# A two-layer graph kernel on one core: one operand moved to PSUM, a normalization split and placed later, other banks

## What was changed

The vb tile, the second operand of the att operation, goes to PSUM banks 6 and 7 instead of SBUF from the second pair on. DVE now takes den(1) to den(5), the first half of o_norm, den(6), the second half, den(7). On ACT both x_hi tiles go ahead of the agg tiles; on POOL x_lo goes ahead of o_power (the root for o), and h_lo waits for the fourth t_lo. The x products use four banks first, so four of them go ahead of the transposed additions, and the norm's rows go behind the sixth. v and o change banks to fit.

```diff
-        o_bank = (0, 1, 4, 5)
-        v_bank = (2, 0, 1, 3)
+        o_bank = (2, 0, 4, 5)
+        v_bank = (1, 2, 0, 3)
-            return bank[late[k % 4] if p < 0 else k % 3]
+            return bank[late[k % 4] if p < 0 else (0, 1, 2, 3, 0, 1, 2, 0)[k]]
-            return 7, (4 if pair < 2 else 2)
+            return 7, (4 if pair < 2 else 1)
+        def vb_of(pair, g):
+            return vb[:, g % 2, :] if pair == 0 else bank[6 + g % 2][:]
...
-                    if p > 0 and l0 and g == 2:
+                    if p > 0 and l0 and g == 1:
                         pe.wait_ge(s["t_done"], 2 * q + 2)
-                    if p > 0 and g < 2:
-                        pe.wait_ge(s["o_done"], 4 * p - 3 + g)
+                    if p > 0 and g == 0:
+                        pe.wait_ge(s["o_done"], 4 * p - 2)
...
                         if l0:
-                            pe.wait_ge(s["t_done"], 2 * q + 2)
+                            pe.wait_ge(s["att_done"], 8 * q + 8)
...
                     pe.wait_ge(s["r_l_done"], p + 1)
-                    if l0:
+                    if new:
+                        pe.wait_ge(s["xw_lo_done"], 8 * r + 4)
+                    elif l0:
                         pe.wait_ge(s["relu_done"], 4 * q + 4)
...
-                    if k < 3:
+                    if k < 4:
                         pe.wait_ge(s["relu_done"], 4 * q + k + 1)
                     else:
-                        pe.wait_ge(s["xw_lo_done"], 8 * r + k - 2)
+                        pe.wait_ge(s["xw_lo_done"], 8 * r + (1, 2, 3, 5)[k - 4])
...
                 if new:
-                    for k in range(3):
+                    for k in range(4):
                         wx_product(k)
                 add_transposed(0)
                 add_transposed(1)
+                if new:
+                    wx_product(4)
+                    wx_product(5)
                 norm_rows()
-                if new:
-                    for k in range(3, 6):
-                        wx_product(k)
-                else:
+                if not new:
                     v_product(0)
...
-                act.activation(vb[:, g % 2, :], b_row[:, j, :], ACT.Copy, scale=v_col[:, j, n:n + 1])\
+                act.activation(vb_of(q, g), b_row[:, j, :], ACT.Copy, scale=v_col[:, j, n:n + 1])\
...
                     z_hi_tile(7)
+                    if new:
+                        x_hi_tile(0)
+                        x_hi_tile(1)
                     for k in range(8):
                         agg_tile(q, k)
-                        if new and k in (1, 3):
-                            x_hi_tile(k // 2)
...
-                                         in1=vb[:, g % 2, :], op0=ALU.mult, op1=ALU.max)\
+                                         in1=vb_of(q, g), op0=ALU.mult, op1=ALU.max)\
...
                     den(q, 0)
                     o_stats()
-                    den(q, 1)
-                    den(q, 2)
-                    den(q, 3)
-                    o_norms()
-                    for k in range(4, 8):
+                    for k in range(1, 6):
                         den(q, k)
+                    if p > 0:
+                        o_norm(p - 1, 0)
+                    den(q, 6)
+                    if p > 0:
+                        o_norm(p - 1, 1)
+                    den(q, 7)
...
-                if p >= 1:
-                    o_power(p - 1)
                 if new:
                     wait(pool, s["wx_mm"], 8 * r)
                     for j in range(0 if at(p, -2) else 2):
                         pool.wait_ge(s["x_hi_done"], 2 * r + j + 1)
                         pool.tensor_tensor(x_lo[:, j], x_in[:, j], x_hi[:, j], ALU.subtract)\
                             .then_inc(s["x_lo_done"], 1)
+                if p >= 1:
+                    o_power(p - 1)
...
                     if l0:
+                        pool.wait_ge(s["t_lo_done"], 4 * p + 4)
                         for k in range(4):
                             h_lo_tile(q, k)
```

More of the change, by code:

```diff
@@ L729, in step @@
                 if new:
-                    for k in range(3):
+                    for k in range(4):
                         xw_hi_tile(p, k)
                 if new:
-                    for k in range(3, 6):
+                    for k in range(4, 6):
                         xw_hi_tile(p, k)
```

## The computation

```python
# layer 0: x (32, 256, 512), adj (256, 256); NEG_SLOPE = 0.01
q, k = einsum('c,bcn->bn', wq, x), einsum('c,bcn->bn', wk, x)
scores = leaky(q[:, None, :] + k[:, :, None])
agg = einsum('bcn,bmn->bcm', x, softmax(scores, -1))
x = layernorm(x + relu(einsum('oc,bcm->bom', adj, agg) + bm))
# layer 1: the nodes are the 256 rows of x, D = 512
z_l, z_g, v = x @ W_lang.T, x @ W_grav.T, x @ W_V.T
A_l = relu(cosine(z_l, z_l)) * not_eye
A_g = exp(-dist2(z_g) / (2 sigma^2)) * not_eye
K = w * rownorm(A_l * adj) + (1 - w) * rownorm(A_g * adj)
return layernorm(x + (K @ v) @ W_O.T)
```

## The kernel as it stood

| | |
|---|---|
| median of 3 runs | 1140.22 us (1139.4 to 1140.89) |
| profiled execution | 1140.47 us, span 1138.7 us |
| granted TensorE clock, mean | 0.975 |
| busy PE / PEld / DVE / ACT / POOL | 92% / 62% / 80% / 58% / 36% |
| chain that ended last | PE 36%, DVE 32%, issue 14%, ACT 9% |
| ACT agg_t waiting for DVE den_inv | 106.1 us in 52 waits |

### Profiler output for the unedited kernel

The page is one execution under the profiler, slowest core; times in us unless marked ns, Lnnn a source line. Parts: engine busy times, 40 slices in busy tenths (PEclk is TensorE's granted clock), DMA queues, the critical chain, the costliest instruction groups (busy, mean ns, idle before and its releaser), DMA issues.

```text
span 1138.7 us, 19658 instructions
## 1 busy us (share of the span) xinstructions
PE 1050.9 (92%) x7189; PEld 703.3 (62%) x7189; DVE 916.0 (80%) x2318; ACT 660.0 (58%) x1267; POOL 411.2 (36%) x340
## 2 busy tenths in 40 slices
PE   7888998989899898998989899898989989899996
PEld 5565757475575756657575575747657575665663
DVE  5776989878788887888878798887878788787856
ACT  2657575656656565565656657565665656556522
POOL 0325345251533515253251534415153351523300
PEclk9999999999999999999999999999999999999998
DMA  7020404113140221403114140311404013030211
GB/s 277 1 75 1 112 1 107 43 38 111 38 112 1 64 86 38 111 5 109 37 38 112 38 112 1 104 45 38 111 34 115 1 55 95 37 75 11 65 37 38
DMA packets 85232, 72.05 MB, mean 63 GB/s; under 512 B 64144, under 2 KB 64656, under 8 KB 83088
## 3 DMA queue, kind: packets, MB, share of 16 engines
q1 hardware_dynamic: 85136, 70.79, 21.0%
HBM read 21.50 MB, written 16.78 MB: 34 GB/s over the span
## 4 chain that ended last, share of the span: by engine, by line
PE 36%; DVE 32%; issue 14%; ACT 9%; POOL 1%; ACTq 0%; POOLq 0%; DVEq 0%
PE bank L250 10%; PE bank L251 10%; PE bank L252 10%; DVE att L933 8%; DVE o L891 4%; DVE h L963 4%; PE bank L334 4%; DVE t_lo L1064 3%; DVE o_stat L877 3%; ACT z_hi L651 3%; DVE z_lo L1038 2%; ACT vb L574 2%; DVE xw_lo L905 2%; DVE a_l L1097 2%; DVE neg_gs L1081 1%
## 5 line engine op out<-in xcount | busy, mean ns | idle before, releaser
L1282 POOL TENSOR_TENSOR att_lo<-att,att_hi 128x512 f16<-128x512 f32 x128 | 160.9, 1262 | 464.4 <-ACT att_hi L580 460.3
L250 PE MATMUL bank<-xw_hi,att_hi 128*128 128x257 f16 x512 | 140.5, 274 | 12.2 <-ACT agg_t L599 8.5
L250 PE MATMUL bank<-ht_hi,z_hi 128*128 128x256 f16 x512 | 144.3, 282 | 0.0
L251 PE MATMUL bank<-ht_lo,z_hi 128*128 128x256 f16 x512 | 143.9, 281 | 0.0
L252 PE MATMUL bank<-ht_hi,z_lo 128*128 128x256 f16 x512 | 143.3, 280 | 0.0
L933 DVE SCALAR_TENSOR_TENSOR att<-a_row,u_col,vb 128x512 f32<-128x512 f32 x128 | 136.9, 1079 | 5.1 <-ACT vb L574 2.6
L252 PE MATMUL bank<-xw_hi,att_lo 128*128 128x257 f16 x512 | 139.5, 272 | 0.0
L251 PE MATMUL bank<-xw_lo,att_hi 128*128 128x257 f16 x512 | 139.2, 272 | 0.0
L1038 DVE TENSOR_TENSOR z_lo<-bank,z_hi 128x512 f16<-128x512 f32 x128 | 87.9, 687 | 51.3 <-ACT z_hi L651 51.3
L599 ACT ACTIVATE agg_t<-bank,den_inv 128x256 f32<-128x256 f32 x128 | 53.9, 473 | 106.1 <-DVE den_inv L898 106.1
L580 ACT ACTIVATE att_hi<-att 128x512 f16<-128x512 f32 x128 | 80.1, 626 | 56.0 <-DVE att L933 52.5
(11 more groups left out here) (175 smaller groups left out, 2752.9 us busy)
## 6 DMA issues: line engine op xcount, KB each, us to landing
x_in<-in_x SPq DMA_DIRECT2D x16, 1024.0 KB, 5.3
x_res<-x_in SPq DMA_DIRECT2D x16, 1024.0 KB, 5.1
out_y<-o SPq DMA_DIRECT2D x32, 512.0 KB, 2.8
agg_t<-in_wl SPq DMA_DIRECT2D x4, 256.0 KB, 3.3
y<-in_wg SPq DMA_DIRECT2D x1, 1024.0 KB, 9.5
o<-in_wv SPq DMA_DIRECT2D x1, 1024.0 KB, 11.7
h<-in_woT SPq DMA_DIRECT2D x1, 1024.0 KB, 13.8
att<-in_adjT SPq DMA_DIRECT2D x1, 256.0 KB, 3.9
```

What stands on the lines that cost most here:

```text
L250: pe.matmul(dst, ah, bh, start=(i == 0 and first), stop=False, skip_group_check=skip)
L251: pe.matmul(dst, ah, bl, start=False, stop=False, skip_group_check=skip)
L1282: pool.tensor_tensor(att_lo[:, n[0], n[1], :], att[:, g % 2, :], att_hi[:, n[0], n[1], :], ALU.subtract).then_inc(s["att_lo_done"], 1)
```

## A guess before measuring

TensorE was taken to bound the 68.0 us step; 2.73 us idle, about 1.7 us slow clock, about 0.6 us and some 0.5 us sum to 5.5 us, 77 us over fourteen steps: 1063 us, range 1047 to 1092.

## Timing with the edit

Change in run time: -7.0%.

The changed kernel takes 1060.74 us (median of 4 runs, 1059.83 to 1061.64) against 1140.1 us before; the ratio is 0.9304, with a 95% interval of 0.9288 to 0.932. The profiled execution has a span of 1058.4 us and a mean granted clock of 0.994.

What follows compares the result with a forecast made beforehand.

Steps and rivals of the forecast that it cites:

- The hole is o_norm stretched by POOL, with the last dens behind it: Before the agg transposes: TensorE idles 2.73 us because DVE's o_norm takes 5.53 us beside POOL's x_lo, delaying the last dens.
- Den(4) and den(5) first, o_norm later: On DVE: den(4) and den(5) go first, den(6) and den(7) come about when their products end, transposes follow at once.
- att at 0.74 us instead of 1.66 us with vb in PSUM: DVE's att beside POOL: one large SBUF operand left, 0.74 us instead of 1.66 us; z_lo, den(0), statistics some 2 us sooner.
- 2.73 us of idle and about 1.7 us of slow clock in a step: TensorE at the agg transposes: saves 2.73 us idle before them and about 1.7 us from clock 0.66 over five microseconds after.
- Idle in the attention products, about 0.6 us: TensorE's attention products: most of their 0.8 us of idle goes, about 0.6 us a step.
- Some 0.5 us around the x products: TensorE's x products: four banks replacing three save some 0.5 us a step.
- The sum: Whole step: the savings add to 5.5 us, in fourteen steps (p = 1 to 14) 77 us, giving 1063 us.
- DVE gives up about 5 us of stretched work: DVE in each step: it loses about 5 us of stretched work and so follows TensorE's shorter step.
- The named danger: Root for o behind x_lo on POOL (4.55 us): o_norm waits, den(6) and den(7) come 1 us later, 1154 us; slower 0.04.

## Afterwards

### Why the prediction was right

The forecast was 1063 us, with 1047 to 1092 as its range; the kernel takes 1060.74 us.

The main cause is a hole of 2.7 us in TensorE's work, in front of the agg transposes, and the slower clock behind it. The hole opens because GpSimd makes x_lo while VectorE (DVE) makes o_norm, which stretches o_norm and delays the last dens, the reciprocals that the agg tiles wait for. GpSimd's att_lo beside DVE's att makes the hole deeper and costs time in the attention products ahead of it. With vb in PSUM and the orders alone, the rest of the change left out, the kernel takes 1065.55 us; with only the rest it takes 1134.16 us, against 1140 us before.

1. "The hole is o_norm stretched by POOL, with the last dens behind it": right. The four operations took 5.53 us beside x_lo and take 1.99 us with x_lo ahead of them. With only the orders on POOL and ACT put back, the half of o_norm beside x_lo took 2.83 us and the half behind it 0.98 us; the kernel took 1077.12 us. The kernel before held the control as well. In its last attention stage no x products are left to make, so there is no x_lo; with vb in SBUF and DVE's old order, o_norm takes 1.92 us there and the transposes do not wait, while the 13 stages with x_lo beside o_norm all have a hole of 2.62 to 2.73 us:

```profile
1050.61 1.92 DVE L891 TENSOR_SCALAR o<-o,o_mv,o_rstd 128x512 f32<-128x512 f32 x4 [1.22 <-POOL o_rstd L1273]
...
1053.89 2.03 PE L334 MATMUL bank<-ident,agg_t 128*128 128x128 f32 x16
```

The Trainium skill says in its page GPSIMD Engine Reference, section Specifications, that the SBUF interfaces are shared with VectorE, with contention for DVE instructions in a 2-port perf mode or with two SBUF inputs. The traces here agree that GpSimd slows o_norm, with 1.4 us against 0.5 us for one operation; that o_norm runs in such a mode no run here shows.

2. "Den(4) and den(5) first, o_norm later": the place on DVE was not needed. With DVE's order alone put back the kernel took 1060.84 us, the same as the changed one. Only with x_lo beside o_norm again did DVE's order show, as 1085.19 us with it put back against 1077.12 us without. The forecast took the two moves together and could not tell them apart.

3. "att at 0.74 us instead of 1.66 us with vb in PSUM": right. All 120 att operations with a PSUM operand have a mean of 739 ns and none takes over 0.75 us, where the mean of all 128 was 1079 ns. They still run beside att_lo, in 105 of the 120 cases by more than 0.3 us; this pair is from the changed kernel:

```profile
521.25 0.74 DVE L940 SCALAR_TENSOR_TENSOR att<-a_row,u_col,bank 128x512 f32<-128x512 f32 x1
...
521.21 1.16 POOL L1291 TENSOR_TENSOR att_lo<-att,att_hi 128x512 f16<-128x512 f32 x1 [0.39 <-ACT att_hi L586]
```

The Trainium skill says in its page SBUF — State Buffer, section "Who interferes with whom", that a DVE instruction with at most one SBUF input, outside the 2-port perf modes, does not contend with GpSimd. The trace agrees for att, which has one SBUF input left and is as short beside att_lo as alone (0.74 us). vb put back in SBUF alone brought the time to 1080.94 us, through waits of 0.46 to 0.60 us inside the attention products, not through a hole before the transposes.

4. "2.73 us of idle and about 1.7 us of slow clock in a step": the idle was right, the clock only for most steps. The transposes have no idle before them, and the granted clock of the five microseconds from their start is 1.00 in every step after the change; before, it was 0.66 in 11 of the 13 steps with the hole and 1.00 in the other two. The clock's price can be read by comparing the two kinds. Most steps before take 67.8 to 68.3 us from one DVE operation to the same one in the next step (s_l, near the end of a step); the one between 608.80 and 675.18 takes 66.38 us, with the same hole of 2.73 us and a clock of 1.00 behind it. From s_l to the transposes the step ahead of it and this one are alike (41.86 and 41.87 us), and from the transposes to the next s_l they take 26.17 and 24.51 us. The difference of 1.66 us lies wholly behind the hole, where the clock differs.

5. "Idle in the attention products, about 0.6 us": undersized. From the first of the 96 attention matmuls to the last it was 11.54 us (568.09 to 579.63) and is 10.49 us (530.14 to 540.63), so 1.05 us are gone.

6. "Some 0.5 us around the x products", where four banks replace three: the mis-sized term. The banks, the four x products ahead, the norm's rows and the later h_lo together are worth 0.21 us a step (62.11 to 61.90 us) and 4.8 us in the whole kernel. TensorE's wait for xw_lo only moved from two short waits in a step to one of 0.80 us, and ahead of the fifth xw_lo DVE now waits 0.61 us for the norm's rows (in the timeline of the steady step, before the operation at 558.59), which stand behind the sixth x product.

7. The sum: 5.5 us a step in 14 steps were forecast, 77 us. The step shown gained 6.13 us (4.10 us up to the transposes, 2.03 us behind them), but only 13 steps have the hole, and two of them had no slow clock, so the average is 5.84 us and the 13 steps give 75.9 us. Another 4.5 us came outside them: 1.96 us in the fourteenth step and 2.50 us ahead of the first s_l. So the path and the mechanism were right, and that the number is off by only 2 us is in part luck: the 5.5 us of a step too many stand against some 4.4 us of undersized steps and the 4.5 us from outside.

8. "DVE gives up about 5 us of stretched work" a step, 70 us in 14 steps: DVE gave up 122.3 us in all, some 29 us of it in h and t_lo, which the later h_lo no longer stretches. That part hardly counts: with the banks and the later h_lo alone DVE's busy time fell by 39.8 us and the kernel gained 6 us.

9. The named danger, o_norm waiting for the root behind x_lo: the wait exists (2.02 us with DVE's order put back, 0.56 us with vb in SBUF) but costs nothing where the dens behind it are still early enough for the transposes.

The gains do not add. With vb alone put back 20 us are lost, with the orders alone 24 us, with both 73 us: with both, the hole is 2.7 us instead of 1.56 us or none, and the clock falls behind it in 9 of 13 steps.

### What to carry to other kernels

When a DVE operation takes twice its usual time in some places, look at what GpSimd does in the same microseconds. Moving the GpSimd work ahead, beside DVE operations that it does not stretch, or one operand to PSUM, can be worth more than moving the DVE operation, whose place by itself was worth nothing here. Ask which of the stretched operations stands ahead of TensorE's next work: freeing o_norm and att, which do, was worth 74.6 us here; freeing h and t_lo was part of a change worth 6 us. Size a hole in TensorE's work with the slower clock that may follow it: taking away both causes of the hole at once, x_lo beside o_norm and att_lo beside att, gave more (73 us) than the two measured singly (24 and 20 us).

### What the runs showed of the hardware that was not expected

The same hole does not always cost the clock. Before the change a hole of 2.73 us was followed by a granted clock of 0.66 in the step that starts near 555 us and by 1.00 in the next, where the transposes took 2.19 us instead of 2.66 us:

```profile
650.67 2.19 PE L334 MATMUL bank<-ident,agg_t 128*128 128x128 f32 x16 [2.73 <-ACT agg_t L599]
...
651.00:656.00 5.00, 5.00 (x46) 4.40 (x45) 3.45 (x5) 3.87 (x7) 2.81 (x2) 1.00 0.28 104
```

Both levels were seen behind that hole. The 0.66 is a mixture of them: inside those five microseconds there is a stretch of three at the lower level, 1.2 GHz (granted clock 0.50), with 2.4 GHz on either side of it:

```profile
584.60:587.60 3.00, 3.00 (x16) 2.24 (x15) 2.93 (x4) 1.75 (x3) 2.44 (x2) 0.50 0.02 5
```

Over the runs, the clock fell behind 20 of the 26 holes of 2.6 to 2.7 us (11 of 13 before, 9 of 13 with vb and the orders put back) and behind none of the 26 of 1.05 and 1.56 us. Why it stayed up behind six of the long ones is open.

GpSimd gained as well: its att_lo beside att has a mean of 1160 ns after the change and 1262 ns before.
